# Mamba-2 mixer kernel: the x of every unit goes through DRAM in 128-byte runs and VectorE transposes it into PSUM

### What does this kernel compute?

```python
hs = silu(conv(in_proj(x)))[..., :8192].reshape(b, s, H, P)
xch = (hs * dt[..., None]).reshape(b, nc, CHUNK, H, P)
Y_diag = jnp.einsum('bzlhn,bzshn,bhzls,bzshp->bzlhp', Cc, Bc, L, xch)
Y = (Y_diag + Y_off).reshape(b, s, H, P) + hs * D[None, None, :, None]
out = rmsnorm_by_group(Y * silu(gate)) * norm_w
return jnp.einsum('bsi,oi->bso', out, out_proj_w)
```

### Which lines change?

All units except units 12 to 15 of the last group now take one way: the x of the unit is stored to DRAM as it is (four stores), is loaded in 128-byte runs with each 32x32 block on its partitions (four loads into one of two buffers), and VectorE transposes the blocks into the PSUM bank that TensorE's transposes wrote, from which the multiply by dt reads. In SyncE's order the loads of the output weights come two tiles later, and stores and loads of x stand where the diff shows them.

```diff
 def by_blocks(g, u):
 
-    return u % 2 == 1 and not (g == G - 1 and u >= ALONE)
+    return not (g == G - 1 and u >= ALONE)
...
-        x_blocks = sb("x_blocks", [P, 4, 4, SQ])
-        x_rows = sb("x_rows", [P, 4, 4, SQ])
+        x_blocks = sb("x_blocks", [P, 2, 4, 4, SQ])
...
-                def park(g, j):
-
-                    sp.wait_ge(s_turn, g * J + j + 1)
-                    sp.dma_start(parked[j % 2], x_blocks[:, :, :, :].rearrange("p b c i -> p (b c i)")
-                                 ).then_inc(s_parked, 16)
-
-                def load_x(g, j):
-
-                    sp.wait_ge(s_parked, 16 * (g * J + j + 1))
-                    wait(sp, s_xdt, g * UNITS + 2 * j)
+                def park(g, u):
+
+                    sp.wait_ge(s_silu, g * CONVS + 4 + u + 1)
+                    rows = parked[u % 4].rearrange("(i a) r -> a i r", a=4)
+                    for a in range(4):
+                        sp.dma_start(rows[a], x_tokens(u // 2, u % 2 * HT, (u % 2 + 1) * HT)[a * SQ:(a + 1) * SQ, :]
+                                     ).then_inc(s_parked, 16)
+
+                def load_x(g, u):
+
+                    sp.wait_ge(s_parked, 64 * (g * UNITS + u + 1))
+                    wait(sp, s_turn, g * UNITS + u - 1)
                     for b in range(4):
-                        sp.dma_start(x_rows[b * SQ:(b + 1) * SQ, :, :, :].rearrange("k a c i -> k a (c i)"),
-                                     parked[j % 2].rearrange("(a k) (b r) -> b k a r", a=4, b=4)[b]
-                                     ).then_inc(s_rows, 16)
+                        sp.dma_start(x_blocks[b * SQ:(b + 1) * SQ, u % 2, :, :, :].rearrange("i a c k -> i (a c) k"),
+                                     parked[u % 4].rearrange("(i a) (c b k) -> b i (a c) k", a=4, c=4, b=4)[b]
+                                     ).then_inc(s_blocks[u % 2], 16)
...
                 def group(g, late):
 
                     for a in range(TILES):
-                        at = x_tile(a, 8)
-                        if at and (late or not at[0]) and by_blocks(g - at[0], 2 * at[1] + 1):
-                            load_x(g - at[0], at[1])
                         if a == 6:
                             load_tables(g)
                         if a >= 6:
                             load_rows(g, a - 6)
                         elif a < 4 and late:
                             load_rows(g - 1, a + 12)
+                        at = x_tile(a, 7)
+                        if at and (late or not at[0]) and by_blocks(g - at[0], 2 * at[1]):
+                            load_x(g - at[0], 2 * at[1])
+                            park(g - at[0], 2 * at[1] + 1)
                         if late or a >= 4:
                             load_tile(g, a)
+                        at = x_tile(a, 6)
+                        if at and (late or not at[0]) and by_blocks(g - at[0], 2 * at[1]):
+                            park(g - at[0], 2 * at[1])
                         at = x_tile(a, 7)
-                        if at and (late or not at[0]) and by_blocks(g - at[0], 2 * at[1] + 1):
-                            park(g - at[0], at[1])
-                        if a in (6, 10, 14):
-                            load_out(g, (a - 6) // 4)
-                        if a == 0 and late:
+                        if at and (late or not at[0]) and by_blocks(g - at[0], 2 * at[1]):
+                            load_x(g - at[0], 2 * at[1] + 1)
+                        if a in (8, 12, 16):
+                            load_out(g, (a - 8) // 4)
+                        if a == 2 and late:
                             load_out(g - 1, 3)
 
                 group(0, False)
                 for g in range(1, G):
                     group(g, True)
-                load_x(G - 1, ALONE // 2 - 1)
                 load_rows(G - 1, 12)
...
-                def turn(g, j):
-
-                    dve.wait_ge(s_silu, g * CONVS + 6 + 2 * j)
-                    wait(dve, s_parked, 16 * (g * J + j))
-                    dve.transpose(x_blocks[:, :, :, :].rearrange("p b c i -> p c b i"),
-                                  x_tokens(j, HT, T).rearrange("p (c b k) -> p c b k", c=4, b=4)
-                                  ).then_inc(s_turn, 1)
-
                 def times_dt(g, u):
                     j, n = u // 2, u % 2
                     if u == 0:
                         dve.wait_ge(s_tab, 16 * (g + 1))
                     if by_blocks(g, u):
-                        dve.wait_ge(s_rows, 64 * (g * J + j + 1))
+                        dve.wait_ge(s_blocks[n], 64 * (g * J + j + 1))
+                        wait(dve, s_xdt, g * UNITS + u)
+                        if u == 0:
+                            wait(dve, s_g, g * UNITS)
+                        dve.transpose(ps[:, BANK_X, :].rearrange("p (c a i) -> p a c i", c=4, a=4),
+                                      x_blocks[:, n, :, :, :]).then_inc(s_turn, 1)
+                        dve.wait_ge(s_turn, g * UNITS + u + 1)
                         wait(dve, s_y, g * UNITS + u - 1)
-                        to = xdt[:, n, :, :, :].rearrange("p c e (d i) -> p c (e d) i", d=2)
-                        of = x_rows[:, :, :, :].rearrange("p a c i -> p c a i")
                     else:
-                        dve.wait_ge(s_xt, xt_done(g, u))
-                        to = xdt[:, n, :, :, :]
-                        of = ps[:, BANK_X, :].rearrange("p (c e f) -> p c e f", c=4, e=2)
-                    dve.tensor_tensor(to, of, dt_g[:, 4 * n:4 * n + 4, 2 * j:2 * j + 2].unsqueeze(3)
+                        dve.wait_ge(s_xt, u - ALONE + 1)
+                    dve.tensor_tensor(xdt[:, n, :, :, :],
+                                      ps[:, BANK_X, :].rearrange("p (c e f) -> p c e f", c=4, e=2),
+                                      dt_g[:, 4 * n:4 * n + 4, 2 * j:2 * j + 2].unsqueeze(3)
                                       .to_broadcast([P, 4, 2, HP]), ALU.mult).then_inc(s_xdt, 1)
...
-                        at = pair_at(t, 7)
-                        if at and (late or not at[0]) and by_blocks(g - at[0], 2 * at[1] + 1):
-                            turn(g - at[0], at[1])
...
-    parked = nc.dram_tensor("parked", (2, P, HT), F32).ap()
+    parked = nc.dram_tensor("parked", (4, P, HT), F32).ap()
```

More of the change, by code:

```diff
@@ L757, in mixer @@
         s_parked = sem("s_parked")
-        s_rows = sem("s_rows")
+        s_blocks = [sem(f"s_blocks{i}") for i in range(2)]
         s_xdt = sem("s_xdt")
@@ L808, in x_tokens @@
             return bs[:, lo:hi] if j % 3 == 2 else xs[:, j % 3, lo:hi]
[L810 to L814, removed]
         def z_tokens(j, lo, hi):
```

### Where does the old version spend its time?

The page is one execution under the profiler, slowest core; times in us unless marked ns, Lnnn a source line. Parts: engine busy times, 40 slices in busy tenths (PEclk is TensorE's granted clock), DMA queues, the critical chain, the costliest instruction groups (busy, mean ns, idle before and its releaser), DMA issues.

```text
span 1595.4 us, 24890 instructions
## 1 busy us (share of the span) xinstructions
PE 1564.7 (98%) x8188; PEld 1234.8 (77%) x8188; DVE 1322.1 (83%) x1835; ACT 1176.4 (74%) x2878; POOL 1067.2 (67%) x686
## 2 busy tenths in 40 slices
PE   6999999999999999999999999999999999999998
PEld 5678777778777877777777877787777877777776
DVE  7972777788988898888988898888988898888986
ACT  5412598868888588868887688858887688858885
POOL 0910278866877577866877577757876577756777
PEclk9999999999999999999999999999999999999999
DMA  7000244433333333332333433322343333333331
GB/s 285 1 27 34 93 121 129 124 94 93 120 120 107 111 120 120 120 95 83 120 120 107 124 118 120 121 90 89 119 126 111 117 108 120 120 93 104 120 113 67
DMA packets 112256, 172.45 MB, mean 108 GB/s; under 512 B 10400, under 2 KB 44192, under 8 KB 112128
## 3 DMA queue, kind: packets, MB, share of 16 engines
q1 hardware_dynamic: 112128, 170.87, 34.1%
HBM read 150.64 MB, written 20.19 MB: 107 GB/s over the span
## 4 chain that ended last, share of the span: by engine, by line
PE 61%; DVE 9%; ACT 7%; DMA 6%; POOL 3%; issue 2%; SPq 2%; DVEq 0%; ACTq 0%
PE ps L917 34%; PE ps L978 5%; PE ps L980 5%; PE ps L979 5%; PE ps L933 5%; DMA parked<-x_blocks 3%; DMA c_row<-decays 2%; PE ps L937 2%; DVE cv L1217 2%; ACT dec L1120 2%; DVE wo_lo L1309 2%; PE ps L951 1%; DVE xdt L1281 1%; PE ps L961 1%; POOL dec L1463 1%
## 5 line engine op out<-in xcount | busy, mean ns | idle before, releaser
L1463 POOL TENSOR_TENSOR dec<-dec,cb 128x768 f32<-128x768 f32 x256 | 488.1, 1907 | 221.9 <-ACT dec L1130 220.9
L1217 DVE SCALAR_TENSOR_TENSOR cv<-ps,par,cv 128x510 f32<-128x510 f32 (+2 forms) x456 | 339.6, 745 | 121.6 <-ACT cv L1104 110.8
L917 PE MATMUL ps<-xn_hi,w_hi 128*128 128x512 f32 x1152 | 323.6, 402 | 4.7 <-POOL w_lo L1453 3.5
L1120 ACT ACTIVATE dec<-c_row,tok_g 128x128 f32<-128x128 f32 x1024 | 325.4, 392 | 0.0
L917 PE MATMUL ps<-xn_lo,w_hi 128*128 128x512 f32 x1152 | 316.7, 397 | 0.0
L917 PE MATMUL ps<-xn_hi,w_lo 128*128 128x512 f32 x1152 | 316.1, 396 | 0.0
L917 PEld LDWEIGHTS ps<-xn_hi,w_lo 128*128 128x128 f32 x1152 | 217.2, 189 | 52.6
L917 PEld LDWEIGHTS ps<-xn_lo,w_hi 128*128 128x128 f32 x1152 | 216.5, 188 | 52.9
L917 PEld LDWEIGHTS ps<-xn_hi,w_hi 128*128 128x128 f32 x1152 | 209.1, 188 | 49.6 <-POOL w_lo L1453 6.3
L1453 POOL TENSOR_TENSOR w_lo<-w_raw,w_hi 128x512 fp32r<-128x512 f32 x142 | 187.3, 1319 | 39.8 <-ACT w_hi L1077 39.8
L1472 POOL TENSOR_TENSOR g_lo<-zs,g_hi 128x512 fp32r<-128x512 f32 x94 | 142.5, 1516 | 105.1 <-ACT g_hi L1141 105.1
(11 more groups left out here) (160 smaller groups left out, 2532.9 us busy)
## 6 DMA issues: line engine op xcount, KB each, us to landing
c_row<-decays SPq DMA_DIRECT2D x128, 512.0 KB, 4.2
w_raw<-w_in SPq DMA_DIRECT2D x145, 260.0 KB, 3.5
wo_raw<-w_out SPq DMA_DIRECT2D x32, 513.0 KB, 3.8
parked<-x_blocks SPq DMA_DIRECT2D x62, 256.0 KB, 3.4
x_rows<-parked SPq DMA_DIRECT2D x248, 64.0 KB, 2.0
raw_g<-w_gate SPq DMA_DIRECT2D x4, 688.0 KB, 10.4
raw_u<-w_up SPq DMA_DIRECT2D x4, 688.0 KB, 14.7
raw_d<-w_down SPq DMA_DIRECT2D x3, 768.0 KB, 18.0
```

What stands on the lines that cost most here:

```text
L917: mm = pe.matmul(ps[:, t % 3, :], w[:, tile % 2, k, :], v[:, k, n * HT:(n + 1) * HT], start=(w is w_hi and v is xn_hi and k == 0), stop=(w ...
L1120: down = act.activation(dec[:, d, 2 * b + e, 2 * z, :], c_row[:, u % 2, e, c:c + P], ACT.Relu, bias=c_g[:, t, h:h + 1], scale=-1.0)
L1217: tap = dve.scalar_tensor_tensor(out=cur, in0=taps_view(ps[:, t % 3, :], 0, S - d), scalar=par[:, tile, 3 - d:4 - d], in1=cur, op0=ALU.mul ...
L1463: pool.tensor_tensor(v, v, cb[:, 2 * n + b, :, :].rearrange("p c l -> p (c l)") .unsqueeze(1).to_broadcast([P, 2, 3 * P]), ALU.mult).then_ ...
```

### How long did it take before?

| | |
|---|---|
| Time, median of 3 | 1596.61 us (1596.05 to 1600.23) |
| Profiled execution, its own time | 1597.16 us |
| Its span | 1595.4 us |
| Granted TensorE clock, mean | 0.999 |
| TensorE matmul busy | 1564.7 us (98%) |
| VectorE busy | 1322.1 us (83%), 163.5 us of the 190 us from 640 to 830 |
| ScalarE busy | 1176.4 us (74%) |
| GpSimd busy | 1067.2 us (67%) |
| DMA, share of 16 engines | 34.1% on the main queue, 112128 packets, 170.87 MB |

### Did it help?

The edit cost 1.8% of the run time.

| | before | after |
|---|---|---|
| Median | 1597.3 us | 1625.57 us (1624.41 to 1627.8, 4 runs) |
| Ratio to before | | 1.0178, interval 1.0164 to 1.0192 |
| Span of the profiled execution | 1595.4 us | 1624.2 us |
| TensorE busy | 1564.7 us | 1552.5 us |
| VectorE busy | 1322.1 us | 1321.3 us |

The change made the kernel 28 us slower. The first fence has the page of the kernel after: busy times, the chain that ended last by engine and line, and the main DMA queue.

The account below looks back on a forecast made before the run. The prediction took TensorE, busy for 98% of the span, as the bound: 62 transpose sets at 0.45 us gain 28 us, less 2 us for moved waits, giving 1571 us, between 1562 and 1602.

Parts of the forecast that it names:

- What the gain rests on: TensorE's stream loses the four 128x128 transposes of each of 62 even units, estimated at 0.45 us a set, 28 us.
- gives and takes about the same: On VectorE, a pair of units costs 2.75 us before and should cost 2.77 us after, staying behind TensorE.
- I take 2 us off the gain for moved waits: Allowance of 2 us, taken off TensorE's 28 us gain, for waits that move.
- TensorE busy for 98% of the span: TensorE bounds the stage, its listed waits a few microseconds, so removed work is worth its full length without new waits.
- The way to the other side that was named: 128-byte packets cost 50 to 60 ns, loads take 7 us, VectorE and TensorE wait: 62 us, near 1630 us; slower 0.20.
- the 25 that the sum had used: DMA queues: 25 ns of an engine per packet, found for 512-byte packets and assumed for 128-byte ones.
- The DMA term: DMA queues: a unit's 2,048 packets take 3.2 us beside 3.6 us of existing share, in a period of about 10.5 us.
- the odd unit's old multiply: VectorE's multiply for an odd unit, 1.365 us within the old pair cost, should become 0.682 us by reading PSUM.

### Why the prediction missed

The forecast was 1571 us, faster with a chance of 0.73; the kernel took 1625.57 us.

**What the gain rests on: right.** The forecast said that 62 sets of four transposes leave TensorE's stream and are worth about 0.45 us each, 28 us. The starts of TensorE's quarters show 0.41 us a set, so 62 x 0.41 = 25 us. The 25 us are an estimate from that. The slow kernel has the 0.41 us too, but only in quarters where nothing waits (13, 25 and 33 of the 36 of a group).

**The step that failed: VectorE "gives and takes about the same", and "I take 2 us off the gain for moved waits".** The sum of the amounts was about right: 0.72 + 0.69 us for every unit against 0.705 + 1.365 for odd and 0.68 for even units, and VectorE's busy time stayed at 1321 us. But the sum of a pair says nothing of where the time stands. The change puts a transpose of 0.72 us at the start of the even unit's quarter, ahead of the gate of the previous pair (the product of y with z that ScalarE splits next). Every engine of the kernel works in a fixed order, so the delay travels: ScalarE waits for the gated z (142 us in all instead of 94), splits the next weight tile late, GpSimd delivers the low half late, and TensorE waits for that and for emptied output banks, 40 us instead of 6. In the kernel before, one weight tile of every group had no slack at all (TensorE waited 0.2 us for its low half, and in the fifth group, where this was followed back, ScalarE and GpSimd had worked up to it without a pause), the next tightest had 0.6 us in most groups, the rest 1.3 us or more from the second group on. TensorE busy for 98% of the span did not show that. The transpose and the multiply standing ahead of the gate are the main cause of the outcome: with the gate put ahead of the transpose and multiply, and nothing else altered, the kernel took 1572.4 us instead of 1625.6, 53 us less. Part of the 53 us may be more than the change had added, since the multiply of 0.68 us stood ahead of the gate in the kernel before as well; that kernel with its own gate first was not run.

**A second cause that the forecast did not price.** The change issues the output-weight loads two tiles later, and ScalarE then waits 15 us for the first load of each group, 1.9 us each time. With that load put back alone, the kernel took 1611.9 us, 13.7 less. With both put right it took 1563.3 us. From there the change as it was is 62 us away: 48.6 by the order (1611.9 to 1563.3) and 13.7 by the weights. The two overlap, since the weights are worth only 9.1 once the gate stands first.

**The way to the other side that was named: the wrong one.** The forecast gave slower a chance of 0.20 by packets of 50 to 60 ns that would starve VectorE. A 128-byte packet took a median of 13 ns, about half of the 25 that the sum had used, no transpose ever waited for its blocks, and with the same bytes loaded in 2,048-byte rows (which leaves the blocks out of place and changes nothing else) the kernel took 1624.5 us, the same. The DMA term, "it fits", was right.

**What was not seen in the gain.** The best kernel of this idea lay lower than the forecast: 34 us under the kernel before, not 26. With only the odd units on the new way and the even ones back on TensorE, the kernel took 1587.3 us, 10 us below the kernel before, with the late weights still in it; with the estimated 25 us of the sets that makes 35. The forecast priced the odd unit's old multiply at 1.365 us. That is the mean of 24 that took 0.67 to 0.70 us, 3 of about 0.8, and 35 that took 1.18 to 2.35, with GpSimd busy for at least two thirds of each; the new one took 0.67 to 0.69 every time. ScalarE's waits for the gated z fell from 94 us to 40 with odd units alone on the new way. The new stores and loads of the odd units changed together with the multiply, so that the multiply made the whole of the 10 us is likely, not shown.

Whether the loss at quarters 4 and 5, the largest of the group, is only the 0.72 us or also the backlog of the SiLU and tap operations of the B and C tiles that stand there was not separated. TensorE waits there for emptied output banks, 13.5 us in all; with the gate first the loss is gone.

### What carries over to other kernels?

When work moves between engines, do not only add up its amount: look at what stands behind it in the receiving engine's order, and follow that result to the bottleneck. A supplier is just in time where the bottleneck waits for it briefly (0.2 us here) and the engines of the path work without a pause up to that point. There 0.7 us in front of it reaches the bottleneck, and a swap of two operations can be worth more than the change itself (53 us here, against the 25 of the transposes). Look at single instructions too and not only at means: a mean of 1.365 us hid times from 0.67 to 2.35. And check a link of the chain of waits against the landing of the transfer and the waits in the code before you believe it. Try the order before you judge the idea: the same operations gave +1.8% and, with two moves in the order, -2.2%.

### What did the runs show of the hardware?

Short packets were cheaper than feared. By the packet records of the kernel after, the 69,632 packets of 128 bytes from 640 to 1020 us took a median of 13 ns each, those of 2,048 bytes 84 ns; in the kernel before, packets of 512 bytes took 27 ns. A quarter of the bytes thus took half of the time. A mean over all packets hides this. In 4 us in which mostly loads of x ran, there were:

```profile
DMA packets 2190, 0.52 MB, mean 130 GB/s; under 512 B 2062, under 2 KB 2062, under 8 KB 2190
...
q1 hardware_dynamic: 2190, 0.52, 65.0%
```

That is 0.65 x 16 x 4 us / 2190 = 19 ns a packet, but 128 of them had 2,080 bytes and took 120 ns each. The Trainium skill, "DMA: Bandwidth & Descriptors", Specifications, gives 512 bytes as the least transfer for full rate. The trace agrees below it, with 10 bytes a ns for 128 bytes against 19 for 512; above it the rate still rose, to 24 for 2,048. The cost lay off the path here. A load of 64 KB took SyncE a median of 627 ns to issue with 512 runs and 421 ns with 32, and landed 2.9 and 2.6 us later.

VectorE's transpose of 128x512 fp32 in 32x32 blocks took 717 ns with PSUM as its target and 705 ns with SBUF. The Trainium skill, "VectorE: DVE Perf Modes", The three transpose paths, says that VectorE transposes a grid of separate 32x32 blocks, as it does here. Its table lists SBUF as where the result goes, and the runs show that PSUM works as well.

The multiply by dt took 0.67 to 0.69 us in every instance when it read PSUM. When it read the rearranged buffer in SBUF, it took 0.67 to 0.70 us in 24 of 62 instances and 1.18 to 2.35 us in 35, and in each of those 35 GpSimd was busy for at least two thirds of the time, against at most a quarter in 23 of the 24 fast ones. All 62 had the same strided output and input, so the strides are not what cost the time.
